# An expert stage's weight conversion: four experts moved into the layer before it, five cut into pieces beside the shared expert's tiles

## The chip, the cores and the metric

The kernel runs on one core of a Trainium2 chip. The metric is the device time of one execution in microseconds (us). Engines are named as in the profile: PE is the matrix engine (PEld its weight loads), DVE the vector engine, ACT the scalar engine, POOL GpSimd, SP the engine that issues most DMAs.

## The reference, cut to what matters

The program runs two transformer-like layers. This change lies in the middle of the first one: a low-rank conditional layer, and behind it a mixture of eight experts with one shared expert, on 2048 tokens of 256 features.

```python
# low-rank layer: a matrix for each of 4 samples
h = gelu(layernorm(cond) @ w1 + b1); xw = h @ w2 + b2          # w2 is 256 x 4096
x_a, x_b = split(xw); layer = base + einsum('bdr,bkr->bdk', x_a, x_b)
x = x + einsum('btc,bco->bto', x, layer)
# experts: top 2 of 8 for each token, and a shared one for all
top_w, sel = top_k(softmax(x @ gate_w.T), 2)
y_e = gelu(x @ W1[e] + b1[e]) @ W2[e] + b2[e]                  # W1[e] 256 x 1024, W2[e] 1024 x 256
out = sum_e combine[:, e] * y_e + gelu(x @ sW1 + sb1) @ sW2 + sb2
```

## The kernel before

`low_rank_layer` (L1390) is a chain. SP loads the small operands, the 4 MB matrix `w2` and the rows `b2` and `base`; one semaphore counts them all, and DVE waits for all five before it writes `aeT` (L1445). PE then multiplies by `w1` and `w2` (L1484), DVE adds the bias row by row (`b2`, L1448), SP sends the result to DRAM and back in another layout (L1427, L1429), PE forms the four matrices (L1491), DVE adds `base` (L1452), and PE applies them to the tokens (L1498) while DVE adds the result (L1456). DVE and ACT are mostly free here. An all-engine barrier ends the layer.

`expert_stream` (L1553) works through 16 tiles of 128 tokens of the shared expert (n from 0 to 15) and then 39 slot tiles of routed rows (n from 16). `hidden(n)` is 48 products with the first weight matrix (L1691), ACT applies the gelu in two halves (L1809) and writes the fp16 half of the result (L1814), DVE writes the rest of it (L1963, called h2 below), and `output` is 48 more products (L1704; L1715 in the slot tiles). Products run in fp16 with each fp32 operand as two parts, so weights have to be converted: **a conversion** of one expert is a search for the largest magnitude of its two matrices (`find_tops`, L1828), a transposition and a spread by PE with two small DVE steps between (`reduce_tops`, L1835), ten one-column DVE steps (`scales`, L1842 to L1852), then ACT's first parts (`part1`, L1773, two instructions) and DVE's second parts (`part2`, L1858, two instructions). Number 0 is the shared expert, numbers 1 to 7 are experts, number 8 is expert 0, which takes over the shared expert's memory at the end. Parts of a number overwrite the raw weights of the number before it, and that sets the order.

Before the change the weights are loaded when the stage begins. Number 0 is converted before the first tile, with all the routing (`route`) between its scales and its part2 on DVE; numbers 1 to 8 are converted at the end of each odd tile, each as one block. In tiles 0 to 7 PE also turns two tiles of token rows (`turn_rows`, L1669), ACT copies them out (`copy_rows`, L1780) and POOL scatters them to slots in DRAM. `x_ps` is one buffer: the second turn waits for the first copy, and `hidden` stands behind it in PE's queue. The slot tiles are read from DRAM by SP, behind the late load of expert 0 (number 8), which waits for the eighth part2. The first slot tile's `hidden(16)` waits for all conversions.

Everything before the low-rank layer and after `hidden(16)` computes what it computed. Each engine runs its own queue in the order of the code; the barriers and semaphores do the rest.

Of the kernel before, what the change touches and what calls it, by code (L numbers as in the profile page):

```python
# [7 lines left out]
F32 = mybir.dt.float32  # L8
# [1378 lines left out]
LOWS = FC + 3  # L1387


def low_rank_layer(nc, K, io, scratch, x1T, x2T):  # L1390

    ident, ones = K
    with ExitStack() as ctx:
        ph = Phase(nc, ctx, "lora")
        (ph.loaded, ph.cond_loaded, ph.dve_step, ph.asked, ph.answered, ph.pe_done, ph.act_done, ph.biased, ph.stored,
         ph.factors, ph.layer_ready) = ph.semaphores(
            "loaded", "cond_loaded", "dve_step", "asked", "answered", "pe_done", "act_done", "biased", "stored", "factors",
            "layer_ready")
# [7 lines left out]
        w2 = ph.sb("w2", [P, DC, 2 * R * D])  # L1406
        b2 = ph.sb("b2", [B, 2 * R * D])
        aeT = ph.sb("aeT", [P, DC, B])
        hT = ph.sb("hT", [P, DC, B])
        ab = ph.sb("ab", [R, B, 2, D])  # L1410
        base = ph.sb("base", [P, DC, D])
        layer = ph.sb("layer", [P, B, DC, D])
        pst = ph.ps("mix", [P, 8, 512])
        with nc.Block() as block:
            @block.sync
            def _(sp):
# [5 lines left out]
                sp.dma_start(w2[:, :, :], io["L0_cond2_w2_R"].rearrange("(c p) n -> p c n", p=P)).then_inc(ph.loaded, 16)  # L1422
                sp.dma_start(b2[:, :], rows(io["L0_cond2_b2_R"], B)).then_inc(ph.loaded, 16)
                sp.dma_start(base[:, :, :], io["L0_cond2_base_layer"].rearrange("(c p) n -> p c n", p=P)
                             ).then_inc(ph.loaded, 16)
                sp.wait_ge(ph.biased, 8)
                sp.dma_start(scratch, b2[:, :]).then_inc(ph.stored, 16)  # L1427
                sp.wait_ge(ph.stored, 16)
                sp.dma_start(ab[:, :, :, :], scratch.rearrange("b (k r d) -> r b k d", k=2, r=R)).then_inc(ph.factors, 16)  # L1429

            @block.vector
            def _(dve):
# [11 lines left out]
                dve.wait_ge(ph.loaded, 16 * 5)  # L1444
                step(dve.tensor_copy(aeT[:, :, :], pst[:, 0, 0:DC * B].rearrange("p (c b) -> p c b", b=B)))  # L1445
                for g in range(8):
                    dve.wait_ge(ph.pe_done, 3 + g)
                    dve.tensor_tensor(b2[:, g * 512:(g + 1) * 512], pst[0:B, g, :], b2[:, g * 512:(g + 1) * 512], ALU.add  # L1448
                                      ).then_inc(ph.biased, 1)
                for b in range(B):  # L1450
# [3 lines left out]
                for b in range(B):  # L1454
# [98 lines left out]
def expert_stream(nc, ph, in_flight, io, ident, ones, comb, slots, pairs, rows_sent, outs_sent, scan, linear, x1T, x2T):  # L1553

    ALL = NT + SLOT_TILES
    with ExitStack() as inner:
# [59 lines left out]
        def raw(x):  # L1616
            at = 1 + x if x < E else E
            return memory[:, at, :].rearrange("p (l n) -> p l n", l=2)
# [1404 lines left out]
```

## Time and profile before

| | us |
|---|---|
| three runs | 3948.97, 3959.83, 3960.59 (median 3959.83) |
| the profiled execution | 3957.2 |
| its span | 3955.5 |
| low-rank layer, 1457 to 1526 | 69 |
| expert stage before its first `hidden`, 1526 to 1567 | 41 |
| tiles 0 to 15 of the shared expert, 1567 to 1766 | 199 |
| slot tiles, 1766 to about 2059 | 293 |

Times of the trace are from the span's start. A row of the view by windows gives a stretch and its length, busy time and instruction count of PE, PEld, DVE, ACT and POOL, then the clock that was granted to PE as a share of 2.4 GHz (0.50 is 1.2 GHz), and the DMA share and rate. A row of the view in order of time gives start, duration, engine, line, what is written and read, and in brackets the idle time ahead of it and what ended it.

### The profile page before, as it was taken

The page shows a single profiled execution, that of the slowest core. Times are in us where ns is not written, and L with a number is a line of the kernel's source. Part 1 is how long each engine was busy: PE and PEld are TensorE (multiplying, and loading weights), DVE is VectorE, ACT ScalarE, POOL GpSimd, SP SyncE. Part 2 cuts the span into 40 slices and gives each one's busy share as a digit, 9 for nine tenths or more (in the row PEclk, how much of TensorE's full clock was granted, in tenths as well). Part 3 has the DMA queues.
Part 4 walks back from the last instruction along what each step waited for, and adds up shares of the span by engine and source line. Part 5 has one row for each costly group of instructions (what it writes and reads, how often), then busy time and mean ns, then how long its engine had stood idle before and what let it go on. Part 6 is the DMA issues. An engine that isn't in the chain of part 4 may idle for free. (4 is left out here: it accounts for less than half of the span.)

```text
span 3955.5 us, 110154 instructions
## 1 busy us (share of the span) xinstructions
PE 3366.3 (85%) x44400; PEld 2183.8 (55%) x44400; DVE 2097.2 (53%) x8270; ACT 1513.6 (38%) x4247; POOL 621.6 (16%) x361
## 2 busy tenths in 40 slices
PE   7896764899999966669986788899999999999899
PEld 3322441222333223557763344479999899999566
DVE  6314453555555515653337544447777777777554
ACT  3465541455454521656652211232222222222222
POOL 0000000567666731401110000000000000000000
PEclk8678886999999977789997899965555555555999
DMA  1000003000000015001111000100000000000000
GB/s 65 1 1 11 1 0 106 1 1 1 1 1 1 1 49 182 34 28 38 37 58 39 25 0 0 53 3 4 4 4 4 5 4 4 4 4 4 6 8 8
DMA packets 53361, 79.47 MB, mean 20 GB/s; under 512 B 11862, under 2 KB 43307, under 8 KB 51980
## 3 DMA queue, kind: packets, MB, share of 16 engines
q1 hardware_dynamic: 49040, 61.76, 4.7%
q0 software_dynamic: 3408, 9.34, 0.7%
q8 instruction: 349, 5.72, 0.6%
q10 hardware_dynamic: 436, 1.59, 0.1%
q14 instruction: 128, 1.05, 0.1%
HBM read 56.01 MB, written 16.67 MB: 18 GB/s over the span
## 5 line engine op out<-in xcount | busy, mean ns | idle before, releaser
L1303 DVE TENSOR_REDUCE diff_mx<-diff_m_ps 128x1 f32<-128x512 f32 x512 | 329.9, 686 | 353.6 <-PE diff_m_ps L1158 353.6
L2644 PE MATMUL gru_sums<-gru_take,gru_u 128*128 128x4 f16 x12288 | 479.2, 167 | 4.7 <-issue 3.9
L2644 PE MATMUL gru_sums<-gru_keep,gru_u 128*128 128x4 f16 x12288 | 471.3, 166 | 1.5
L2644 PEld LDWEIGHTS gru_sums<-gru_take,gru_u 128*128 128x128 f16 x12288 | 432.0, 105 | 4.9 <-issue 4.0
L2644 PEld LDWEIGHTS gru_sums<-gru_keep,gru_u 128*128 128x128 f16 x12288 | 410.8, 104 | 16.9 <-issue 1.2
L1260 ACT ACTIVATE diff_probs<-diff_s_ps 128x512 f32<-128x512 f32 x512 | 277.9, 594 | 221.6 <-PE diff_s_ps L1152 220.5
L1152 PE MATMUL diff_s_ps<-diff_qk 32*128 32x512 f32 x1024 | 292.5, 645 | 63.3 <-DVE diff_mx L1303 55.7
L2644 PE MATMUL gru_sums<-gru_rh,gru_u 128*128 128x4 f16 x6144 | 277.6, 170 | 27.5 <-DVE gru_rh L2713 4.3
L1158 PE MATMUL diff_m_ps<-diff_qk 32*128 32x512 f32 x1024 | 294.2, 651 | 6.4 <-DVE diff_mx L1303 6.4
L1349 POOL TENSOR_TENSOR diff_sums<-diff_sums,diff_probs 128x2048 f32<-128x2048 f32 x64 | 289.4, 4522 | 31.4 <-ACT diff_probs L1260 31.1
L2644 PEld LDWEIGHTS gru_sums<-gru_rh,gru_u 128*128 128x128 f16 x6144 | 235.2, 106 | 69.9 <-DVE gru_rh L2713 6.6
L1691 PE MATMUL moe_h_ps<-lin_wout,moe_weights 128*128 128x128 f16 x2640 | 237.2, 237 | 28.2 <-DVE lin_wout L1866 23.9
L2682 ACT ACTIVATE gru_r<-gru_sums 128x8 f32<-128x8 f32 x512 | 91.0, 178 | 431.5 <-PE gru_sums L2644 431.5
L2743 POOL COPY stream_b<-gru_h 128x512 f32 x8 | 8.8, 1105 | 1456.4 <-DVE gru_h L2731 1456.4
L1691 PEld LDWEIGHTS moe_h_ps<-lin_wout,moe_weights 128*128 (+1 forms) x2640 | 196.9, 105 | 68.7 <-issue 22.7
L1152 PEld LDWEIGHTS diff_s_ps<-diff_qk 32*128 32x128 f32 x1024 | 80.5, 185 | 206.6 <-ACT diff_probs L1260 112.2
L1345 POOL TENSOR_TENSOR diff_sums<-diff_probs 128x2048 f32<-128x2048 f32 x32 | 145.2, 4537 | 303.8 <-ACT diff_probs L1260 303.8
L1179 PE MATMUL diff_mix<-diff_xn,diff_wqk 128*128 128x512 f32 x256 | 131.3, 637 | 42.3 <-ACT diff_xn L1244 41.3
L2696 DVE COPY gru_sums<-gru_gx 128x24 f32 (+1 forms) x514 | 103.6, 202 | 110.4 <-PE gru_sums L2636 40.6
L2690 ACT ACTIVATE gru_hh<-gru_sums 128x8 f32<-128x8 f32 x512 | 91.1, 178 | 179.6 <-PE gru_sums L2644 179.6
L1809 ACT ACTIVATE lin_wqkv<-moe_h_ps,moe_table 128x128 f32<-128x128 f32 x312 | 117.0, 454 | 82.5 <-PE moe_h_ps L1691 82.5
L655 ACT ACTIVATE hyp_probs<-hyp_s_ps 128x1024 f32<-128x1024 f32 x128 | 124.0, 1021 | 61.8 <-PE hyp_s_ps L616 59.2
(474 smaller groups left out, 5728.3 us busy)
## 6 DMA issues: line engine op xcount, KB each, us to landing
moe_weights<-in_L_ffn_W SPq DMA_DIRECT2D x16, 1024.0 KB, 12.8
expert_slots<-diff_blank SPq DMA_DIRECT2D x1, 5031.0 KB
stream_a<-expert_slots SPq DMA_DIRECT2D x39, 129.0 KB, 2.0
lora_w<-in_L_cond_w_R SPq DMA_DIRECT2D x1, 4096.0 KB
moe_both<-expert_pairs SPq DMA_DIRECT2D x4, 1024.0 KB, 9.6
stream_b<-in_x SPq DMA_DIRECT2D x4, 512.0 KB, 10.3
hyp_wf<-in_L_cond_w_f SPq DMA_DIRECT2D x2, 1024.0 KB, 8.4
stream_b<-in_xT SPq DMA_DIRECT2D x1, 2048.0 KB, 13.3
```

The lines of the kernel that those rows point to most:

```text
L655: act.activation(probs[:, u % RING, 2 * half:2 * half + 2, :], s_ps[:, n % SLOTS, :, :], ACT.Exp, scale=1.0 / math.sqrt(HD)).then_inc(ph.p ...
L1152: pe.matmul(s_ps[:, (n + hh) % 3, :], k[at:at + 32, kt * P:(kt + 1) * P], q[at:at + 32, :], start=True, stop=True, tile_position=(at, 0)). ...
L1158: pe.matmul(m_ps[:, (m + hh) % 3, :], q[at:at + 32, kt * P:(kt + 1) * P], k[at:at + 32, :], start=True, stop=True, tile_position=(at, 0)). ...
L1179: last = pe.matmul(mix[:, :], wqk[:, kind, c, new % PAIRS * P:(new % PAIRS + 1) * P], xn[:, new // PAIRS % 2, c, :], start=(c == 0), stop= ...
L1260: act.activation(probs[:, kt, 2 * w + hh, :], s_ps[:, n % 3, :], ACT.Exp, scale=1.0 / math.sqrt(HD)).then_inc(ph.probs_ready, 1)
L1303: dve.tensor_reduce(mx[:, i % 2, kt, at:at + 1], m_ps[:, m % 3, :], X_AXIS, ALU.max).then_inc(ph.maxes_ready, 1)
L1345: pool.tensor_tensor(total, probs[:, 0, :, :], probs[:, 1, :, :], ALU.add).then_inc(ph.added, 1)
L1349: pool.tensor_tensor(total, total, probs[:, kt, :, :], ALU.add).then_inc(ph.added, 1)
L1691: last = pe.matmul(h_ps[:, n % 2, m, :], w1(pw, c * FF + m * P, P), xparts[:, n % 2, px, c, :], start=(i == 0 and c == 0), stop=(i == 2 an ...
L1809: act.activation(hf[:, m, :], h_ps[:, n % 2, m, :], ACT.Gelu, bias=low(n)[:, m:m + 1], scale=low(n)[:, FC:FC + 1]).then_inc(ph.gelu_done, 1)
L2644: last = pe.matmul(sums[:, par, g, m * B:(m + 1) * B], part[:, g, c, m * P:(m + 1) * P], state[:, c * B:(c + 1) * B], start=False, stop=(l ...
L2696: dve.tensor_copy(sums[:, par, :, 0:N], gx[:, :, :, t].squeeze(3)).then_inc(ph.inputs_ready, 1)
```

## The change

A class `ExpertWeights` holds the weights' memory, the gate weights, the biases and the found maxima, and is made before the low-rank layer, whose `w2`, `b2`, `layer` and `ab` now lie in the memory of later numbers. `EARLY = 4`: numbers 0 to 3 are loaded behind `base` on SP's queue in the low-rank layer and converted there. Their eight searches stand between DVE's bias additions and the `base` additions, their scale is set while PE applies the first matrix, ACT writes the first parts, and DVE writes the second parts between and behind its four output additions. The waits on loads are split: PE waits for `w1` and for `w2`, DVE for `b2` and `base`. The trip to DRAM and back is issued by ACT. A second barrier's worth of semaphores is cleared at the layer's end.

In the expert stage the first search covers only the tokens and the biases, the ranking stands between it and its reduction, `route` follows tile 0, and the copying of rows runs in tiles 2 to 9. Numbers 4 to 8 are converted at `SCALED_AT = (2, 5, 8, 11, 15)`: the search in two pieces of one matrix behind the halves of the tile before, the scale within the tile, and part1 and part2 as four pieces of one matrix within the tile and the next. Number 8 loads after the part2 of number 7.

```diff
-                sp.wait_ge(ph.biased, 8)
-                sp.dma_start(scratch, b2[:, :]).then_inc(ph.stored, 16)
...
+                for x in range(EARLY):
+                    experts.load(sp, io, x, ph.weights_loaded[x])
...
+                beside = {3: (0, 0), 5: (0, 1), 6: (1, 0), 7: (1, 1)}
+                dve.wait_ge(ph.b2_loaded, 32)
                 for g in range(8):
                     dve.wait_ge(ph.pe_done, 3 + g)
...
+                    if g in beside:
+                        find_tops(*beside[g])
+                for x in range(2, EARLY):
+                    for k in range(2):
+                        find_tops(x, k)
...
+                part2(0)
+                add_out(0)
+                add_out(1)
+                part2(1)
+                add_out(2)
+                add_out(3)
+                for x in range(2, EARLY):
+                    part2(x)
...
+                for x in range(EARLY):
+                    if x >= 1:
+                        act.wait_ge(ph.part2_ready, 2 * x - 1)
+                    for k in range(2):
+                        act.activation(experts.parts(x, 0, k), experts.raw(x)[:, k, :], ACT.Copy, scale=mult[:, x, k:k + 1]
+                                       ).then_inc(ph.part1_ready, 1)
...
+                    if b == 1:
+                        pe.wait_ge(ph.tops_reduced, 1)
+                        pe.matmul(small_ps[:, P:P + 2 * EARLY], ones[0:2 * EARLY, :], diag[:, 1:], start=True, stop=True
+                                  ).then_inc(ph.tops_spread, 1)
...
-                    if n < NT and n % 2 == 1 and n // 2 + 1 < E:
-                        part1(n // 2 + 1)
-                    if n == NT - 1:
-                        part1(E)
+                        if k == 0 and n - 1 in SCALED_AT and n - 1 != SCALED_AT[-1]:
+                            part1(EARLY + SCALED_AT.index(n - 1), 1)
+                    if n in SCALED_AT:
+                        part1(EARLY + SCALED_AT.index(n), 0)
...
+                    if n - 1 in SCALED_AT[:-1]:
+                        part2(EARLY + SCALED_AT.index(n - 1), 0)
+                    if n == NT:
+                        part2(E, 1)
+                    if n in SCALED_AT:
+                        reduce_tops(SCALED_AT.index(n) + 1, 2)
...
-                    if n < NT and n % 2 == 0:
-                        find_tops(n // 2 + 1)
-                    elif n < NT:
-                        scales(n // 2 + 1)
-                        part2(n // 2 + 1)
+                    if n - 1 in SCALED_AT[:-1]:
+                        part2(EARLY + SCALED_AT.index(n - 1), 1)
+                    if n == NT - 1:
+                        part2(E, 0)
```

How the queues stand, first DVE's at the end of the low-rank layer, before (the bias additions, the `base` additions, the output additions):

```order
L1448 TENSOR_TENSOR lora_b<-lora_mix,lora_b 4x512 x8
L1452 TENSOR_TENSOR lora_layer<-lora_mix,lora_base 128x512 x4
L1456 TENSOR_TENSOR stream_a<-lora_mix,stream_b 128x2x512 x4
L1946 TENSOR_REDUCE moe_found<-stream_a 128x1
L1828 TENSOR_REDUCE moe_found<-moe_weights 128x2
```

and now (L1513 adds the bias, L1492 searches, L1522 adds `base`, L1500 writes second parts, L1506 adds the output):

```order
L1513 TENSOR_TENSOR moe_weights<-lora_mix,moe_weights 4x512
L1492 TENSOR_REDUCE lora_found<-moe_weights 128x1 x5
L1522 TENSOR_TENSOR moe_weights<-lora_mix,lora_base 128x512 x4
...
L1531 TENSOR_SCALAR lora_mult<-lora_mult 128x8
L1500 SCALAR_TENSOR_TENSOR moe_weights<-moe_weights,lora_mult 128x2048 x2
L1506 TENSOR_TENSOR stream_a<-lora_mix,stream_b 128x2x512 x2
L1500 SCALAR_TENSOR_TENSOR moe_weights<-moe_weights,lora_mult 128x2048 x2
L1506 TENSOR_TENSOR stream_a<-lora_mix,stream_b 128x2x512 x2
L1500 SCALAR_TENSOR_TENSOR moe_weights<-moe_weights,lora_mult 128x2048 x4
L2037 TENSOR_REDUCE moe_found<-stream_a 128x1
```

Eight searches and eight second parts have come in, four of these behind the last output addition.

Second, DVE's queue in an odd tile of the shared expert, before (`lin_wout` is the token tile's second part, `scan_w` and `lin_proj` are h2, `stream_b` takes the output):

```order
L1866 SCALAR_TENSOR_TENSOR lin_wout<-stream_a,moe_mult,lin_wout 128x256
L1963 SCALAR_TENSOR_TENSOR scan_w<-lin_wqkv,moe_lows,scan_w 128x512 x2
L1835 TENSOR_REDUCE moe_diag<-moe_small_ps 4x1
L1836 TENSOR_SCALAR moe_diag<-ident,moe_diag 4x4
L1874 SCALAR_TENSOR_TENSOR stream_b<-moe_y_ps,moe_lows,stream_b 128x2x128
...
L1852 TENSOR_SCALAR moe_lows<-moe_undo 128x1
L1858 SCALAR_TENSOR_TENSOR moe_weights<-moe_weights,moe_mult 128x2048 x2
L1866 SCALAR_TENSOR_TENSOR lin_wout<-stream_a,moe_mult,lin_wout 128x256
```

and now in tiles 2 and 3:

```order
L1955 SCALAR_TENSOR_TENSOR lin_wout<-stream_a,moe_xmult,lin_wout 128x256
L1921 TENSOR_REDUCE moe_diag<-moe_small_ps 2x1
L1922 TENSOR_SCALAR moe_diag<-ident,moe_diag 2x2
L2061 SCALAR_TENSOR_TENSOR lin_proj<-lin_wqkv,moe_lows,lin_proj 128x512
...
L2061 SCALAR_TENSOR_TENSOR lin_proj<-lin_wqkv,moe_lows,lin_proj 128x512
L1963 SCALAR_TENSOR_TENSOR stream_b<-moe_y_ps,moe_lows,stream_b 128x2x128
L1955 SCALAR_TENSOR_TENSOR lin_wout<-stream_a,moe_xmult,lin_wout 128x256
L1948 SCALAR_TENSOR_TENSOR moe_weights<-moe_weights,moe_mult 128x2048
L2061 SCALAR_TENSOR_TENSOR scan_w<-lin_wqkv,moe_lows,scan_w 128x512 x2
L1963 SCALAR_TENSOR_TENSOR stream_b<-moe_y_ps,moe_lows,stream_b 128x2x128
L1948 SCALAR_TENSOR_TENSOR moe_weights<-moe_weights,moe_mult 128x2048
```

The second parts stand behind a token tile's second part now, one on each side of the next tile's h2, and the reduction stands ahead of h2.

Third, ACT's queue from tile 2 to tile 4, now (L1858 is part1, L1865 copies rows, L1876 is the token tile's first part):

```order
L1858 ACTIVATE moe_weights<-moe_weights,moe_mult 128x2048
L1865 COPY moe_rows_out<-moe_x_ps 128x2x256 x2
L1876 ACTIVATE lin_wout<-stream_a,moe_xmult 128x256
L1896 ACTIVATE lin_wqkv<-moe_h_ps,moe_lows 128x128 x4
L1901 ACTIVATE scan_w<-lin_wqkv,moe_lows 128x512
L1858 ACTIVATE moe_weights<-moe_weights,moe_mult 128x2048
L1896 ACTIVATE lin_wqkv<-moe_h_ps,moe_lows 128x128 x4
L1901 ACTIVATE scan_w<-lin_wqkv,moe_lows 128x512
L1865 COPY moe_rows_out<-moe_x_ps 128x2x256 x2
```

where before both first parts stood together ahead of the copies:

```order
L1773 ACTIVATE moe_weights<-moe_weights,moe_mult 128x2048 x2
L1780 COPY moe_rows_out<-moe_x_ps 128x2x256 x2
L1791 ACTIVATE lin_wout<-stream_a,moe_mult 128x256
L1809 ACTIVATE lin_wqkv<-moe_h_ps,moe_lows 128x128 x4
L1814 ACTIVATE lin_proj<-lin_wqkv,moe_lows 128x512
```

One of the two first parts now stands ahead of the copies, the other between the halves of a gelu.

## Rows read from the trace of the kernel before

**Rows 1.** By windows: PE, PEld, DVE, ACT, POOL busy, clock, DMA share, GB/s.

```profile
1457.00:1526.00 69.00, 40.31 (x90) 16.68 (x90) 15.81 (x25) 1.91 (x4) 0.00 (x0) 0.75 0.20 72
1526.00:1567.00 41.00, 15.93 (x74) 14.80 (x75) 29.61 (x115) 6.27 (x6) 1.54 (x9) 0.54 0.99 345
1593.00:1766.00 173.00, 105.37 (x1440) 99.98 (x1437) 111.72 (x171) 100.57 (x180) 51.15 (x63) 0.81 0.10 35
```

**Rows 2.** PE's waits from 1567 to 1766: total us, times, longest.

```profile
PE moe_x_ps L1669 <- ACT moe_rows_out L1780: 24.6, 8, 5.6
PE moe_h_ps L1691 <- DVE lin_wout L1866: 23.9, 4, 9.5
PE moe_x_ps L1680 <- DMA stream_a<-expert_slots: 13.3, 1, 13.3
```

**Rows 3.** The tile `moe_weights`: instructions of a conversion, duration ns min/median/max.

```profile
L1773 ACT ACTIVATE moe_weights<-moe_weights,moe_mult x18: 1985/1988/2003, 1551.1 to 1758.0; 128x2048 f16<-128x2048 f32 x18
L1858 DVE SCALAR_TENSOR_TENSOR moe_weights<-moe_weights,moe_mult x18: 2343/2350/2354, 1560.7 to 1762.2; 128x2048 f16<-128x2048 f32 x18
L1828 DVE TENSOR_REDUCE moe_found<-moe_weights x9: 4406/4410/4421, 1537.2 to 1743.3; 128x2 f32<-128x4096 f32 x9
```

**Rows 4.** In order of time, the low-rank layer's chain.

```profile
1478.50 15.24 PE L1484 MATMUL lora_mix<-lora_w,lora_hT 128*4 128x512 f32 x32 [0.51 <-ACT lora_hT L1466]
1500.64 7.19 PE L1491 MATMUL lora_mix<-lora_ab 8*128 8x256 f32 x16 [6.90 <-DMA lora_ab<-factor_rows]
1508.61 15.65 PE L1498 MATMUL lora_mix<-stream_b,lora_layer 128*128 128x512 f32 x32 [0.78 <-DVE lora_layer L1452]
1514.00 1.23 DVE L1456 TENSOR_TENSOR stream_a<-lora_mix,stream_b 128x1024 f32<-128x1024 f32 x1 [5.44 <-PE lora_mix L1498]
1524.30 1.23 DVE L1456 TENSOR_TENSOR stream_a<-lora_mix,stream_b 128x1024 f32<-128x1024 f32 x1 [2.21 <-PE lora_mix L1498]
```

**Rows 5.** In order of time, from the expert stage's start to its first tile.

```profile
1527.92 12.84 PE L1722 MATMUL moe_y_ps<-moe_spare,stream_a 128*128 128x8 f32 x64 [3.67 <-DMA moe_spare<-in_L_ffn_gate_w_T]
1547.31 0.09 DVE L1895 MATCH_VALUE_LOAD moe_spare<-moe_spare,lin_wqkv 128x8 f32 x1
1560.08 0.48 DVE L1942 TENSOR_TENSOR lin_wqkv<-moe_spare 128x312 f32<-128x312 f32 x1
1567.22 4.17 PE L1691 MATMUL moe_h_ps<-lin_wout,moe_weights 128*128 128x128 f16 x48
1574.48 0.75 DVE L1963 SCALAR_TENSOR_TENSOR lin_proj<-lin_wqkv,moe_lows,lin_proj 128x512 f16<-128x512 f32 x1 [1.40 <-ACT lin_proj L1814]
```

**Rows 6.** By windows, `hidden` to `hidden`: tiles 2, 3, 12 to 15, and 19.

```profile
1592.70:1601.80 9.10, 8.21 (x102) 7.94 (x100) 6.47 (x7) 6.04 (x13) 6.50 (x8) 0.75 0.17 60
1601.80:1618.10 16.30, 7.72 (x106) 6.73 (x105) 8.84 (x19) 9.82 (x15) 4.80 (x8) 0.78 0.10 33
1704.80:1715.50 10.70, 5.55 (x97) 5.36 (x96) 6.53 (x15) 8.87 (x14) 2.09 (x2) 0.90 0.01 2
1715.50:1724.80 9.30, 8.16 (x99) 7.89 (x99) 8.47 (x12) 4.50 (x11) 0.00 (x0) 0.75 0.00 0
1724.80:1744.20 19.40, 6.06 (x100) 5.83 (x100) 9.17 (x18) 8.52 (x13) 2.09 (x2) 0.73 0.42 136
1744.20:1765.70 21.50, 10.60 (x151) 10.15 (x149) 12.63 (x21) 9.08 (x14) 2.09 (x2) 0.82 0.00 1
1785.40:1792.60 7.20, 7.13 (x74) 5.73 (x73) 2.25 (x5) 4.82 (x11) 0.96 (x1) 1.00 0.13 40
```

**Rows 7.** In order of time, pieces of tile 3: PE, then ACT.

```profile
1601.83 2.84 PE L1691 MATMUL moe_h_ps<-lin_wout,moe_weights 128*128 128x128 f16 x48
1603.69 1.51 ACT L1809 ACTIVATE lin_wqkv<-moe_h_ps,moe_lows 128x128 f32<-128x128 f32 x4 [0.67 <-PE moe_h_ps L1691]
1605.23 0.72 ACT L1814 ACTIVATE scan_w<-lin_wqkv,moe_lows 128x512 f16<-128x512 f32 x1
1613.19 3.89 ACT L1773 ACTIVATE moe_weights<-moe_weights,moe_mult 128x2048 f16<-128x2048 f32 x2 [3.46 <-DVE moe_lows L1852]
```

More of the change, by code:

```diff
@@ L1500, in _ @@
                     last.then_inc(ph.pe_done, 1)
+        in_flight.rejoin()
         ph.rejoin()
@@ L1764, in _, with part1 @@
                 answer = Answers(act, ph.asked, ph.answered)
[L1766 to L1770 removed]
+                def part1(x, layer):
+                    act.wait_ge(ph.scales_ready, x - EARLY + 2)
+                    if EARLY < x < E:
+                        act.wait_ge(ph.part2_ready, 2 * (x - EARLY))
+                    if x == E and layer == 1:
                         act.wait_ge(ph.out_ready, NT)
[L1772 to L1774 removed]
+                    act.activation(parts(x, 0, layer), raw(x)[:, layer, :], ACT.Copy, scale=mult[:, layer:layer + 1]
+                                   ).then_inc(ph.part1_ready, 1)
                 def copy_rows(t):
@@ L1855, in part2 @@
-                def part2(x):
-                    dve.wait_ge(ph.part1_ready, x + 1)
-                    for layer in range(2):
-                        last = dve.scalar_tensor_tensor(out=parts(x, 1, layer), in0=raw(x)[:, layer, :],
-                                                        scalar=mult[:, layer:layer + 1], in1=parts(x, 0, layer),
-                                                        op0=ALU.mult, op1=ALU.subtract)
-                    last.then_inc(ph.part2_ready, 1)
+                    last = dve.tensor_reduce(found[:, layer:layer + 1], raw(x)[:, layer, :], X_AXIS, ALU.max, apply_absolute_value=True)
@@ new lines, in find_tops, with reduce_tops, bounds @@
+                    if layer == 1:
+                        last.then_inc(ph.tops_found, 1)
+                def reduce_tops(k, width):
+                    dve.wait_ge(ph.tops_turned, k + 1)
+                    step(dve.tensor_reduce(diag[0:width, 0:1], small_ps[0:width, 0:P], X_AXIS, ALU.max))
+                    dve.tensor_scalar(diag[0:width, 1:1 + width], ident[0:width, 0:width], diag[0:width, 0:1], None, ALU.mult
+                                      ).then_inc(ph.tops_reduced, 1)
+                def bounds(first, size):
+                    own, tops = lows[:, first:first + size, :], experts.tops[:, first:first + size, :]
+                    product, bound, after = [undo[:, i, 0:size] for i in range(3)]
+                    step(dve.tensor_scalar(product, tops[:, :, 0], highest[:, 0:1], None, ALU.mult))
+                    dve.tensor_scalar(own[:, :, FC], product, PART_TOP ** -2, None, ALU.mult)
+                    step(dve.scalar_tensor_tensor(out=bound, in0=product, scalar=float(D), in1=highest[:, 1 + first:1 + first + size],
+                                                  op0=ALU.mult, op1=ALU.add))
+                    step(dve.reciprocal(product, bound))
+                    dve.tensor_scalar(own[:, :, FC + 1], product, 8 * PART_TOP, None, ALU.mult)
+                    step(dve.tensor_tensor(after, bound, tops[:, :, 1], ALU.mult))
+                    return dve.tensor_scalar(own[:, :, FC + 2], after, PART_TOP ** -2 / 8, None, ALU.mult)
```

340 lines of the change are left out of this document (194 added, 146 removed).

## The prediction

> **What bounds the kernel now.** I read the stages by windows first. In the 173 us from the third tile's first product to the end of the shared expert no engine is full: PE 105, DVE 112, ACT 101 us, at a granted clock of 0.81 [rows 1]. So the stage is a chain of waits, and PE's waits say which: 24.6 us for ACT's row copies, 23.9 us for DVE's second part of the token tile, 13.3 us for the first slot row from DRAM [rows 2]. All three are late because of the conversions. A conversion is 4.41 us of search, 2 x 1.99 of ACT and 2 x 2.35 of DVE [rows 3], and the first parts stand ahead of the copies, the second parts ahead of the next token tile. The reader can see the price in the tile periods: 9.1 us for tile 2 with no block, 16.3 for tile 3 with one; without row copies 10.7 and 9.3; 19.4 and 21.5 at the end [rows 6]. A slot tile takes 7.2 [rows 6]. Ahead of the tiles lie 41 us in which PE is busy 16 and DVE 30 [rows 1], and ahead of these the low-rank layer, where ACT is busy 2 us and DVE 16 of 69 [rows 1]. From `hidden(16)` on nothing changes, so the whole effect is how far 1765.7, its start (end of the last but one row of [rows 6]), moves.
>
> **The change part by part.**
>
> *Low-rank layer, first half.* PE's `w2` products no longer wait for `base`, which can start them a few us before 1478.50 [rows 4]. Against that, DVE searches between the bias additions, 2.2 us a matrix (half of 4.41), which holds the last addition up by some 3 us; and the 8.4 MB of four experts' weights at 345 GB/s [rows 1] need 24 us behind `w2`, so from about 1474 to 1498. The last search then ends at about 1502, before the four matrices are finished (1500.64 + 7.19 = 1507.8 [rows 4]). I take the start of the output products, 1508.61 [rows 4], as unmoved; bounds are -3 (the early start kept) and +5 (the trip to DRAM, 6.9 us of waiting [rows 4], held behind the last of the loads).
>
> The trip is now issued by ACT while SP's loads run. The Trainium skill (DMA: Bandwidth & Descriptors, "Issuing engines are not separate DMA queues") says that DMAs of all issuing engines run on the same 16 DMA engines and interleave, which speaks against moving 8 MB in front of it; under "Queues, rings and completion order" it says that an engine takes turns between queues by packets, so the trip would not wait for the whole load. By the first alone the sum would be 5 us worse, by the second about 1; no row of before has both at once.
>
> *Low-rank layer, second half.* Here DVE becomes the bound. PE's first batch ends 5.4 us after its start (1514.0 [rows 4]); only then comes the spread of the maxima, with three DVE steps some 1.3 us, and ACT's first part 2.0: DVE begins at 1517.3. Its queue then holds eight second parts and four output additions, all serial: 8 x 2.35 + 4 x 1.23 = 23.7 us [rows 3, 4], to 1541.0, where the last addition ended at 1525.5 before [rows 4]. ACT's eight first parts (16 us) run ahead of it. With the second clearing of semaphores, half a us by estimate, **+16**.
>
> *Front of the expert stage.* From 1526.26 to the first product took 41.0 us [rows 1, 5]. Gone from it are the search, the conversion and the routing of number 0. What is left is a chain: PE's gate products, 12.8 us [rows 5], which DVE never had to wait for before and now does; ranking, sixteen small instructions like the 0.09 of [rows 5] and a few more, 1.6 by estimate; reduction, spread and ten small steps, 3.4 (ACT waited 3.46 for such a set in tile 3 [rows 7]); first and second part of the token tile, 1.0; waits between engines 0.4. That is 19.2, so **-21.8**. Bounds: 17 if the clock of the gate products rises (0.54 mean in this stretch [rows 1]), 23 if each handover costs more.
>
> *Tiles 0 and 1.* Tile 0 takes 8.0 us to its last h2 (1567.22 to 1575.2 [rows 5]). Then DVE runs the routing, 13.3 us (1547.31 to 1560.56 [rows 5]), before the second part of tile 2. So `hidden(2)` starts 21.8 us after `hidden(0)`, against 25.5 (1567.2 to 1592.7 [rows 5, 6]): **-4**. The routing is not hidden here: PE's two other products take 6 of its 13 us.
>
> *Tiles 2 to 15.* Three kinds. (a) A tile in which a conversion's scale is set (2, 5, 8 with row copies). From `hidden`: products 2.84 and again 2.84 [rows 7], turning, reduction, spread and the scale 3.2 (most of the 3.46 [rows 7]), an h2 in between 0.75 [rows 5], then ACT's first part 2.0 [rows 3], then copy and turn about 1.1, and `hidden` of the next tile may start: 12.7, with a cold clock 13.5. Before it was 16.3 [rows 6]. (b) The tile behind it: first half product 1.5 to 2.5, two gelu halves of 1.51 + 0.72 [rows 7] with the other first part, 2.0, between them, copy and turn 1.1: 9.5. (c) The third: the same without the 2.0, 7.5 to 8.4 by the parts, below the 9.1 of tile 2 [rows 6], which ran at clock 0.75; I take 8. DVE's search of 2 x 2.2 and second parts of 2 x 2.35 stand between h2's that are early, and 3 tiles hold 31 us for some 20 us of DVE work, so they hide; if they don't, each costs its length. Tiles 2 to 7 are thus 2 x 31 = 62, tile 8 13.5, tile 9 6.2 (`hidden(10)` has no copy ahead of it).
>
> Tiles 10 to 14 have no copies and one conversion. Before, two tiles with one conversion took 20.0 (10.7 + 9.3 [rows 6]); a plain one is at least the 5.7 of its products and near the slot tile's 7.2. I take 40 for the five: four plain at 7.2 and 11 for tile 11. The jump of 19.4 before `hidden(15)` was the slot row queued behind the late load, which was issued only after the eighth part2 in tile 13. Now the load is issued in tile 12, two tiles earlier, so this wait ends by itself. Tile 15 is a tile of kind (a) with a second part more: 12.7 + 2.35, less copy and turn, 14 (before 21.5 [rows 6]). Sum: 62 + 13.5 + 6.2 + 40 + 14 = 136, against 173.0: **-37**. The last piece of number 8 now falls into slot tile 16, 2.0 on ACT and 2.35 on DVE; the slot tiles are PE-bound (7.13 of 7.2 [rows 6]), so the next tile's products cover it, at most +2; I take +0.5.
>
> *Sum.* 16 - 21.8 - 4 - 37 + 0.5 = **-46**. Against the profiled execution's own 3957.2 (its span is 3955.5; it lies 2.6 under the median of the three runs) that is **3911**.
>
> **The rivals.**
>
> *Conversions half exposed.* If a conversion in pieces costs what the block cost above a plain tile, 16.3 - 9.1 = 7.2 [rows 6], then eight tiles at 9.1, six at 7.2 and five conversions at 7.2 are 152, and the sum is 16 - 21.8 - 4 - 21 + 0.5 = -30: 3927. For it: every new piece adds a wait, and behind the waiting instruction on DVE stands an h2 for which PE waits. Against it: the pieces are half as long.
>
> *Wholly exposed: slower.* The reduction now stands ahead of h2 in DVE's queue, waits for PE's turning behind the output products, and these wait for the h2 of the tile before. If that knot makes all of a conversion serial (4.41 + 3.2 + 3.98 + 4.7 = 16.3 [rows 3], the 3.2 as above) on top of 9.1 for each of fourteen tiles, the tiles are 127 + 81 = 208, +35, and the sum 16 - 21.8 - 4 + 35 + 0.5 = +26: 3983. It decides from about 11 us a conversion, where 127 + 55 = 182 eats the other 9.3 us of gain. Against it: in tile 3 before, a conversion wholly in line, search included, showed 7.2.
>
> *Warm clock.* With shorter waits PE may keep 1.00 instead of 0.81 [rows 1]. `hidden` took 4.2 us in tile 0 and 2.84 in tile 3 [rows 5, 7]; with two thirds of my cold allowances gone, some 10 us: 3901.
>
> *Not what it says.* The order of the instructions shows the pieces where the change puts them, so I give this nothing.
>
> **How the numbers follow.** The forecast 0.70, half exposed 0.14, warm 0.11, wholly exposed 0.05. The range has to leave out 0.2: from 3896, the warm case with the better bounds of the first two parts, to 3934, the half exposed case with the worse bounds (+5 and +4, less 2). A measurement of this kernel can tell 0.3%, 12 us, from no change, so faster means under 3948. Forecast, warm and nearly all of half exposed are faster: 0.92; same 0.04, slower 0.04.
>
> **What would show it.** In the profile after: the low-rank layer's last output addition near 1532 with four second parts behind it, ending near 1541; the first `hidden` 19 to 20 us after the stage's first instruction; `hidden(2)` about 22 us later; three-tile periods near 31 with copies; `hidden(15)` to `hidden(16)` near 14 and no wait for a slot row over 5 us; slot tiles still 7.2. Wrong would be: PE's trip wait over 10 us in the low-rank layer (loads in the way), PE waiting over 3 us for `lin_wout` in tiles without copies (pieces exposed), or slot tiles that have slowed.

## The result and the profile after

The changed kernel took 3917.6 us (median of 3900.3, 3915.1, 3920.2 and 3927.2). Its ratio to the kernel before is 0.990, 95% interval 0.986 to 0.993. The forecast was 3911, faster, with a range of 3896 to 3934. The profiled execution took 3920.2 us, its span is 3918.1. In the traces the start of `hidden(16)`, measured from the first product of the low-rank layer, moved from 302.5 to 265.6 us, that is by -37 where the sum said -46. So the time and its sign were right, and two terms of the sum were clearly too good.

The view by windows, whose columns are those of [rows 1], with the low-rank layer, the expert stage up to `hidden(2)`, and the tiles from there to `hidden(16)`:

```profile
1463.00:1546.00 83.00, 45.14 (x93) 18.19 (x93) 49.46 (x38) 17.29 (x11) 0.00 (x0) 0.71 0.45 154
1546.00:1587.70 41.70, 27.60 (x219) 26.55 (x219) 22.90 (x114) 14.25 (x29) 3.82 (x11) 0.66 0.59 206
1587.70:1728.60 140.90, 103.55 (x1439) 98.50 (x1439) 88.33 (x138) 91.75 (x177) 65.03 (x78) 0.86 0.15 49
```

The last row answers to the third of [rows 1]: PE has the same products, 104 us, but they take 141 us and not 173, and DVE and ACT have shed 23 and 9 us of work. Conversion work is found in the first row instead, where DVE is now busy 49 us and ACT 17, for 16 and 2 in the first of [rows 1].

PE's waits from 1560 to 1729, total, times and longest, which answer to [rows 2]:

```profile
PE moe_x_ps L1753 <- ACT moe_rows_out L1865: 20.2, 8, 4.0
PE moe_h_ps L1775 <- DVE lin_wout L1955: 8.6, 3, 4.5
PE moe_y_ps L1788 <- DVE scan_w L2061: 3.0, 2, 2.6
PE moe_x_ps L1764 <- DMA stream_a<-expert_slots: 2.6, 1, 2.6
```

The wait for DVE's token tile fell from 23.9 to 8.6 us, the wait for the slot row from 13.3 to 2.6. The wait for ACT's row copies is nearly what it was, 20.2 for 24.6, although fewer first parts stand ahead of the copies (e2 comes back to this).

PE in order of time (start, duration, engine, line, written and read, idle time ahead): `w2` products, four matrices, first output batch, spread of the maxima, last two output batches of the low-rank layer; below it DVE: the first two second parts, the last addition, the last four second parts, the first search and the copy of the gates in the expert stage.

```profile
1473.66 15.91 PE L1584 MATMUL lora_mix<-moe_weights,lora_hT 128*4 128x512 f32 x32 [8.06 <-DMA moe_weights<-in_L_cond_w_R]
1501.70 7.19 PE L1591 MATMUL lora_mix<-moe_weights 8*128 8x256 f32 x16 [12.12 <-DMA moe_weights<-factor_rows]
...
1509.67 6.48 PE L1604 MATMUL lora_mix<-stream_b,moe_weights 128*128 128x512 f32 x8 [0.48 <-DVE moe_weights L1522]
1516.09 0.38 PE L1599 MATMUL lora_small<-lora_diag,ones 8*128 8x8 f32 x2
...
1525.06 9.05 PE L1604 MATMUL lora_mix<-stream_b,moe_weights 128*128 128x512 f32 x16 [4.96 <-DVE stream_a L1506]
...
1519.26 4.61 DVE L1500 SCALAR_TENSOR_TENSOR moe_weights<-moe_weights,lora_mult 128x2048 f16<-128x2048 f32 x2 [2.14 <-ACT moe_weights L1562]
...
1534.15 1.22 DVE L1506 TENSOR_TENSOR stream_a<-lora_mix,stream_b 128x1024 f32<-128x1024 f32 x1 [2.21 <-PE lora_mix L1604]
1535.29 9.25 DVE L1500 SCALAR_TENSOR_TENSOR moe_weights<-moe_weights,lora_mult 128x2048 f16<-128x2048 f32 x4
1546.18 4.42 DVE L2037 TENSOR_REDUCE moe_found<-stream_a 128x1 f32<-128x4096 f32 x1 [1.63 <-PEq L126]
...
1560.01 0.29 DVE L1979 COPY lin_wqkv<-moe_y_ps 128x128 f32<-128x128 f32 x1 [8.90 <-PE moe_y_ps L1805]
```

Against [rows 4] the `w2` products start 4.8 us earlier, but two things take this back: the searches between the bias additions, behind which the store is issued 2.9 us after the last of these products (0.7 before), and the trip to DRAM, which is 3 us longer. PE's wait ahead of the four matrices is 12.1 us for 6.9. From 1516 DVE's serial chain sets the end, as forecast. In the expert stage DVE waits 8.9 us for the gate products, which it did not do before [rows 5].

The starts of `hidden` for tiles 0 and 1 (one row), 2 to 5, 10, 15 and 16, which answer to [rows 5, 6]:

```profile
1565.71 7.52 PE L1775 MATMUL moe_h_ps<-lin_wout,moe_weights 128*128 128x128 f16 x96 [2.87 <-DVE lin_wout L1955]
1587.75 4.10 PE L1775 MATMUL moe_h_ps<-lin_wout,moe_weights 128*128 128x128 f16 x48 [4.46 <-DVE lin_wout L1955]
1600.52 4.53 PE L1775 MATMUL moe_h_ps<-lin_wout,moe_weights 128*128 128x128 f16 x48
1610.49 4.47 PE L1775 MATMUL moe_h_ps<-lin_wout,moe_weights 128*128 128x128 f16 x48
1620.02 4.31 PE L1775 MATMUL moe_h_ps<-lin_wout,moe_weights 128*128 128x128 f16 x48
...
1672.22 2.84 PE L1775 MATMUL moe_h_ps<-lin_wout,moe_weights 128*128 128x128 f16 x48
...
1712.57 4.47 PE L1775 MATMUL moe_h_ps<-lin_wout,moe_weights 128*128 128x128 f16 x48
1728.61 4.52 PE L1775 MATMUL moe_h_ps<-lin_wout,moe_weights 128*128 128x128 f16 x48 [0.44 <-issue]
```

The first three-tile period, 2 to 5, is 12.8 + 10.0 + 9.5.

### The profile page after: what moved, and what is told of

It reads as the page before. It is cut to its first block and busy times, and to the rows that moved or that the text cites. A ratio compares the mean times of both kernels' runs of the same rounds, so it can differ in the third digit from the quotient of the medians.

```text
span 3918.1 us, 110117 instructions
## 1 busy us (share of the span) xinstructions
PE 3363.2 (86%) x44394; PEld 2179.8 (56%) x44394; DVE 2096.0 (53%) x8237; ACT 1513.8 (39%) x4247; POOL 628.5 (16%) x361
## 5 line engine op out<-in xcount | busy, mean ns | idle before, releaser
L2748 PE MATMUL gru_sums<-gru_rh,gru_u 128*128 128x4 f16 x6144 | 278.9, 170 | 26.6 <-DVE gru_rh L2817 4.1
```

Of the source, the lines that this page charges most:

```text
L2748: last = pe.matmul(sums[:, par, g, m * B:(m + 1) * B], part[:, g, c, m * P:(m + 1) * P], state[:, c * B:(c + 1) * B], start=False, stop=(l ...
```

## The experiments

One table serves all of them. It gives the length of each stretch in the profiled execution in us: A is the first product of the low-rank layer, S the first instruction of the expert stage, h(n) the start of `hidden(n)`; then the median of the runs and the ratio to the kernel before with its interval.

| kernel | A to S | S to h(0) | h(0) to h(2) | h(2) to h(10) | h(10) to h(16) | A to h(16) | median | ratio |
|---|---|---|---|---|---|---|---|---|
| before | 63.1 | 41.0 | 25.5 | 92.0 | 80.9 | 302.5 | 3959.5 | |
| changed | 83.1 | 19.6 | 22.0 | 84.5 | 56.4 | 265.6 | 3917.6 | 0.990 (0.986 to 0.993) |
| changed, again (e9) | 81.1 | 19.5 | 22.0 | 83.9 | 56.3 | 262.8 | 3906.9 | 0.990 (0.987 to 0.993) |
| e1 whole blocks | 82.3 | 19.5 | 22.2 | 91.8 | 61.2 | 277.1 | 3933.2 | 0.995 (0.992 to 0.998) |
| e2 row turns | 83.1 | 19.5 | 22.3 | 74.2 | 55.5 | 254.6 | 3910.3 | 0.988 (0.984 to 0.992) |
| e3 early spread | 75.8 | 19.5 | 22.3 | 85.0 | 56.6 | 259.2 | 3905.3 | 0.989 (0.986 to 0.993) |
| e4 gate products | 81.3 | 10.2 | 21.9 | 85.5 | 53.3 | 252.2 | 3913.9 | 0.990 (0.986 to 0.994) |
| e5 undisturbed trip | 93.2 | 19.5 | 22.1 | 84.6 | 56.8 | 276.1 | 3922.7 | 0.993 (0.989 to 0.996) |
| e6 three early | 75.2 | 19.5 | 21.9 | 89.9 | 57.1 | 263.7 | 3924.2 | 0.992 (0.988 to 0.995) |
| e7 tile 10 | 83.2 | 19.5 | 22.0 | 87.1 | 51.8 | 263.7 | 3925.1 | 0.993 (0.990 to 0.996) |
| e8 four edits | 76.6 | 10.2 | 22.0 | 74.2 | 55.5 | 238.5 | 3893.1 | 0.984 (0.980 to 0.988) |
| e10 three edits | 76.6 | 10.2 | 22.0 | 73.7 | 56.7 | 239.2 | 3901.2 | 0.987 (0.983 to 0.992) |

The medians move by several us between runs of one kernel, so edits worth less than 15 us are judged by the stretch that they touch, and the medians decide only between large ones. Each stretch comes from one trace; e9 shows how far that goes.

**e1: what the pieces are worth.** The conversions of numbers 4 to 8 become whole blocks again; the four early ones stay. On DVE (ACT and PE alike):

```diff
+                    if n in SCALED_AT:
+                        reduce_tops(SCALED_AT.index(n) + 1, 2)
...
                     if n >= 1:
                         take_out(n - 1)
...
+                    if n + 1 in SCALED_AT:
+                        for k in range(2):
+                            find_tops(EARLY + SCALED_AT.index(n + 1), k)
+                    if n in SCALED_AT:
+                        scales(EARLY + SCALED_AT.index(n))
+                        for k in range(2):
+                            part2(EARLY + SCALED_AT.index(n), k)
```

> The four early conversions stay; the five others are whole blocks again as in the kernel before (both searches at the end of the tile ahead, scale and both second parts at the end of the tile, both first parts one after the other). Theory (most of the 36 us between hidden(2) and hidden(16) comes from having five conversions there and not nine, and from the earlier slot load, little from the pieces): three tiles with row copies cost 16.3 + 9.1 + 9.1 = 34.5 by the tile periods of the kernel before, where the pieces took 12.8 + 10.0 + 9.5 = 32.3, so +2.2 for each of three conversions, some +3 for each of the two others: hidden(2) to hidden(16) about 153 us for 140.9, and the whole about 12 us longer than the changed kernel, near 3930 us. Rival (the pieces carry the gain: a block costs its 16 us of serial work): five times 16 less what the pieces cost, hidden(2) to hidden(16) 165 to 173 us, the whole near 3945 us or above. Second rival (pieces are worth nothing): 141 us, the whole unchanged within 3 us. The low-rank layer and the front are as in the changed kernel in all three.

From `hidden(2)` to `hidden(16)` it took 153.0 us, as the theory said. In order of time, `hidden(2)`, (5), (6) and (16):

```profile
1572.51 4.48 PE L1775 MATMUL moe_h_ps<-lin_wout,moe_weights 128*128 128x128 f16 x48 [4.06 <-DVE lin_wout L1951]
...
1606.20 2.84 PE L1775 MATMUL moe_h_ps<-lin_wout,moe_weights 128*128 128x128 f16 x48
1623.14 4.79 PE L1775 MATMUL moe_h_ps<-lin_wout,moe_weights 128*128 128x128 f16 x48
...
1725.53 4.82 PE L1775 MATMUL moe_h_ps<-lin_wout,moe_weights 128*128 128x128 f16 x48 [6.53 <-DVE lin_wout L1951]
```

A tile with a block costs 16.9 us (1606.2 to 1623.1), like the 16.3 of [rows 6]. The pieces are worth 12 of the 32 us that this stretch gained; among the 12 is the half of number 8's parts that only pieces let fall behind `hidden(16)`. The other 20 are left by subtraction for the smaller number of conversions (five, where the kernel before had seven in this stretch, not the nine of the expectation) and for the earlier late load, less what two more tiles with row copies cost. No run separates these.

**e2: is PE's wait for ACT's row copies on the path?** The second row turn goes to the bank of the maxima.

```diff
...
-                    if t >= 1:
-                        pe.wait_ge(ph.rows_copied, t)
+                    if t >= 2:
+                        pe.wait_ge(ph.rows_copied, t - 1)
+                    into = x_ps if t % 2 == 0 else small_ps
+                    if t % 2:
+                        pe.wait_ge(ph.scales_ready, 1 + sum(m < t // 2 + 2 for m in SCALED_AT))
...
```

> The second of the two row turns that PE makes ahead of a tile goes into the other bank (that of the maxima), so that PE no longer waits between the two for ACT's row copy. In the changed kernel PE waits 20.2 us in eight places for these copies. Theory (these waits stand on the path of the tiles with copies, half of each): ACT's first gelu of a tile starts 1 to 1.5 us earlier in each of eight tiles, hidden(2) to hidden(10) 8 to 12 us shorter than its 84.5 us (1587.75 to 1672.22). Rival (ACT's own queue sets the period; PE's wait is only the place where it shows): PE's wait moves from the copies to h2 of the tile before, and the same stretch stays within 3 us of 84.5.

`hidden(2)` to `hidden(10)` fell from 84.5 to 74.2 us: the theory, and about half of the wait, as it said. The three longest of PE's waits from 1580 to 1720:

```profile
PE moe_small_ps L1748 <- DVE moe_diag L1927: 9.2, 5, 3.9
PE moe_y_ps L1793 <- DVE lin_proj L2066: 7.0, 4, 3.2
PE moe_y_ps L1793 <- DVE scan_w L2066: 6.4, 4, 2.6
```

The copies are gone from the whole list. What PE waits for now is DVE's maxima and its h2.

**e3: does DVE's chain set the end of the low-rank layer?** One number changes on PE.

```diff
-                    if b == 1:
+                    if b == 0:
                         pe.wait_ge(ph.tops_reduced, 1)
```

> In the low-rank layer PE spreads the maxima ahead of its first output batch instead of behind it. Theory (DVE's chain of second parts and additions sets the end of the layer, and it begins only when the scales are there): in the changed kernel DVE begins its second parts at 1519.3 and ends at 1544.5; now it begins near 1514, and the layer ends 4 to 5 us earlier, with the same 25 us from the first second part to the last. Rival (PE's output batches and the waits of the additions for them set it): DVE begins earlier but waits for the batches; the end moves by less than 2 us.

DVE in order of time: the first second parts, the last four, and the expert stage's first search.

```profile
1491.84 4.62 DVE L1500 SCALAR_TENSOR_TENSOR moe_weights<-moe_weights,lora_mult 128x2048 f16<-128x2048 f32 x2 [2.14 <-ACT moe_weights L1562]
...
1506.91 9.25 DVE L1500 SCALAR_TENSOR_TENSOR moe_weights<-moe_weights,lora_mult 128x2048 f16<-128x2048 f32 x4
1517.80 4.42 DVE L2037 TENSOR_REDUCE moe_found<-stream_a 128x1 f32<-128x4096 f32 x1 [1.63 <-PEq L126]
```

From the first second part to the end of the last it takes 24.3 us (25.3 in the changed kernel), and A to S is 7.3 shorter than in the changed kernel, 5.3 shorter than in its second execution. The start of this chain sets the end: the theory, somewhat larger than the 4 to 5 us expected.

**e4: do the gate products set the front?** They move into the tail of the low-rank layer.

```diff
...
+                pe.wait_ge(ph.small_loaded, 64)
+                for t in range(NT):
+                    if t % (NT // B) == 0:
+                        pe.wait_ge(ph.layer_ready, B + t // (NT // B) + 1)
+                    for c in range(DC):
+                        pe.matmul(pst[:, 6, t * E:(t + 1) * E], x2T[:, c, t * P:(t + 1) * P], experts.wg[:, c, :], ...
...
```

> PE's 32 small gate products move from the start of the expert stage into the tail of the low-rank layer, each quarter behind its output addition, where PE has no other work; DVE copies their 128 columns out at the end of that layer. Theory (the gate products set the front: DVE waited 8.9 us for them ahead of the ranking): the stage's first instruction to hidden(0) falls from 19.6 to 10.5 to 11.5 us, the low-rank layer's end moves by at most 0.5 us, together -8 us. Rival (they only move their length: PE's last quarter ends behind DVE's last second part): the low-rank layer ends 4 us or more later and half of the gain is gone. Second rival (another chain of the front was as long): hidden(0) within 3 us of 19.6.

PE's gate products, DVE's first search of the expert stage, and `hidden(0)`:

```profile
1530.16 9.31 PE L1615 MATMUL lora_mix<-moe_wg,stream_a 128*128 128x8 f32 x64
...
1542.60 4.42 DVE L2040 TENSOR_REDUCE moe_found<-stream_a 128x1 f32<-128x4096 f32 x1 [1.65 <-PEq L126]
...
1552.81 8.38 PE L1785 MATMUL moe_h_ps<-lin_wout,moe_weights 128*128 128x128 f16 x96 [2.87 <-DVE lin_wout L1960]
```

The front takes 10.2 us for 19.6, and the products end 3 us before the stage begins: the gate products were the bound, and they cost nothing in the tail (A to S is 81.3 us, between the changed kernel's two executions). That `hidden(10)` to `hidden(16)` is 3 us shorter here too was not expected; the part on tiles 2 to 15 says where it lies.

**e5: why was the trip longer?** The loads of numbers 2 and 3 wait until the factors are back.

```diff
                 for x in range(EARLY):
+                    if x == 2:
+                        sp.wait_ge(ph.factors, 16)
```

> The loads of the third and fourth early expert wait until the factors are back from DRAM, so that the trip runs with no other transfer beside it. Theory (the trip was 3 us longer than in the kernel before, 9.2 for 6.2 us from the issue of the store to the first product, because loads of about 380 GB/s run beside it): the trip falls to 6.0 to 6.5 us and PE's wait ahead of these products from 12.1 to about 9. Rival (it is longer because ACT issues it and not SP, or because the source lies in another tensor): it stays at 9 us. Either way the two last searches then wait for their loads and stand ahead of the layer's additions on DVE, so that the whole becomes 5 to 10 us longer than the changed kernel; that part decides nothing.

By windows, from the issue of the store to the first product: the changed kernel, then e5, then the kernel before.

```profile
1492.50:1501.70 9.20, 0.00 (x1) 0.00 (x1) 7.05 (x4) 0.00 (x0) 0.00 (x0) 0.63 0.67 230
```
```profile
1481.80:1488.00 6.20, 0.00 (x0) 0.00 (x0) 2.18 (x1) 0.00 (x0) 0.00 (x0) 0.68 0.12 21
```
```profile
1494.50:1500.60 6.10, 0.00 (x0) 0.00 (x0) 0.00 (x0) 0.00 (x0) 0.00 (x0) 0.81 0.12 21
```

Without the 230 GB/s beside it the trip is what it was, though ACT issues it, and PE's wait is 9.1 us, as expected. The two late searches make A to S 10.1 us longer. In all kernels with four early loads running it took 6.8 to 9.2 us; in e6, whose three loads had ended, 6.2. So the price of the loads was 0.7 to 3.0 us.

**e6: the price of a conversion in either place.** `EARLY = 3`, and pieces behind tiles 2, 4, 6, 8, 11 and 15.

> Three experts are converted early in place of four, and six in pieces, behind tiles 2, 4, 6, 8, 11 and 15. This prices one conversion in either place. Theory (early costs DVE's 4.7 us of second parts, in the tiles a conversion in pieces costs about 5): the low-rank layer ends 4.5 to 5 us earlier; hidden(2) to hidden(10), 84.5 us in the changed kernel, becomes 89 to 91; the whole is the same within 3 us. Rival (the early place is cheaper, the pieces cost 8 us or more a conversion with row copies): 4 us or more longer. Second rival (the pieces are hidden, only the kinds of tile change places): 4 us or more shorter.

`hidden(2)` to `hidden(10)` is 89.9 us, 5.4 more, and A to S 7.9 less, of which 3.0 are the undisturbed trip and the rest the 4.7 of two second parts. From A to `hidden(16)` it is 263.7 where the changed kernel had 265.6 and 262.8. By the traces the fourth early conversion brings nothing and costs nothing: the theory. The median misses its "same within 3 us": it lies 6.6 us above the changed kernel's first and 17.3 above its second. But the runs also differ in their mean granted clock, and at an equal one they agree: at 0.788 three runs of e6 took 3919.9, 3922.4 and 3928.8 us, two of the changed kernel 3920.1 and 3921.9.

**e7: is the late load still on the path?** The fourth piecewise conversion moves to tile 10.

> The fourth conversion in pieces moves one tile up (tile 10 for 11), so that its last second part, which releases the late load of 2 MB, comes a tile earlier. Theory (the late load is still on the path: in the changed kernel DVE waits 3.1 us for it in tile 14 ahead of an h2, and PE for that): DVE's wait goes, hidden(10) to hidden(16), 56.4 us, becomes 52 to 54. Rival (the load was covered by the waits for ACT and PE around it): 56.4 within 1 us.

DVE's waits from `hidden(10)` to `hidden(16)` in the changed kernel, third row, show the load; in e7 there is no such row, and the slot row is gone from PE's waits too.

```profile
DVE lin_proj L2061 <- ACT lin_proj L1901: 5.3, 2, 2.8
DVE scan_w L2061 <- ACT scan_w L1901: 3.5, 2, 3.3
DVE moe_found L1915 <- DMA moe_weights<-in_L_ffn_W: 3.1, 1, 3.1
```

`hidden(10)` to `hidden(16)` fell from 56.4 to 51.8 us, and 4.0 of this lie in the two tiles behind the load (tile 14 takes 5.6 for 8.4, tile 15 14.8 for 16.0), so the load was on the path. But the search now stands in a tile with row copies, and `hidden(2)` to `hidden(10)` rose by 2.6. Of 4.6 us 2.0 are left, within what two executions of one kernel differ here, so the move as a whole is not shown to pay.

**e8 and e10: the edits together,** with and without tile 10.

> The changed kernel with the spread ahead of the first output batch, the gate products in the low-rank layer's tail, the second row turn in the other bank and the fourth conversion at tile 10. The single edits took 6.7 us off the low-rank layer's tail, 9.4 off the front (and 1.2 in the tail), 10.3 off hidden(2) to hidden(10); 3 are expected of the last. Theory (they lie in stretches that follow each other): about -29 us against the changed kernel, near 3888 us, hidden(0) 10.2 us after the stage's first instruction, hidden(2) to hidden(16) 126 to 128. Rival (the tail of the low-rank layer now holds gate products that end behind DVE's shorter chain): 3 to 4 us of it are lost there.

> The three larger edits together, with the fourth conversion at tile 11 again. Theory (tile 10 took back in the tiles with copies what it gave behind them: 87.1 for 84.5 us and 51.8 for 56.4): without it hidden(2) to hidden(16) is 129 to 131 us, as with it (129.6), first w2 product to hidden(16) 226 to 229, and the total is that of the four edits within 5 us, near 3893. Rival (the late load comes back onto the path, 3 us of DVE's wait and PE's behind it): 133 us and a total 3 to 5 us longer.

In order of time, e8's gate products, `hidden(0)`, (2) and (16):

```profile
1509.58 11.08 PE L1615 MATMUL lora_mix<-moe_wg,stream_a 128*128 128x8 f32 x64
1532.89 7.14 PE L1790 MATMUL moe_h_ps<-lin_wout,moe_weights 128*128 128x128 f16 x96 [2.88 <-DVE lin_wout L1965]
1554.92 5.30 PE L1790 MATMUL moe_h_ps<-lin_wout,moe_weights 128*128 128x128 f16 x48 [4.11 <-DVE lin_wout L1965]
...
1684.55 4.47 PE L1790 MATMUL moe_h_ps<-lin_wout,moe_weights 128*128 128x128 f16 x48 [0.48 <-issue]
```

From A to `hidden(16)` they take 238.5 and 239.2 us, 24 to 27 less than the changed kernel's two executions. DVE waits only 0.6 us for the gate products in the tail. `hidden(2)` to `hidden(16)` is 129.6, above the 126 to 128 expected: beside the row turns tile 10 brought nothing (130.4 without it, inside the 129 to 131 expected). Both beat the changed kernel in the trace. In the median e8 does so by 24.6 us against its first runs and 13.8 against its second, e10 by 16.5 and 5.8, and e10 lies 8.1 above e8 where 5 was the limit expected. The medians of six runs are too uncertain to size this. At an equal mean granted clock, 0.789, the runs of e8 and e10 took 3895.6 to 3898.9 us, those of the changed kernel 3913.9 and 3927.2, which agrees with the traces.

**e9: the changed kernel again.**

> The changed kernel itself once more, beside the kernel before and the next kernel. It gives the common level: its four first runs lay between 3900 and 3927 us. Theory: the stage times are properties of the program, so hidden(2) to hidden(16) is 140.9 us within 1, the first w2 product to hidden(16) 255 within 2, and a different total comes from other stages; the median lies within 8 us of 3917.6. Rival: the stage itself varies from execution to execution by several us, and the single-edit comparisons of one trace each are worth no more than that.

`hidden(2)` to `hidden(16)` was 140.2 us (140.9) and A to `hidden(16)` 262.8 (265.6), of which 1.5 are a shorter trip. The median, 3906.9, lies 11 under the first; over all sixteen runs it is 3911.3. So a stretch is good to about 1 us, the low-rank layer to 2, and the total moved for reasons that lie elsewhere (below). From the first `w2` product to `hidden(16)` it was 251.3 us for 255. The theory's 2 us for that and its 8 for the median were each a little too narrow.

## Why the prediction was right, and where it was not

*What bounds the kernel.* Right: a chain of waits, and shortening it moved the end. That no engine is full still holds (PE 104 of 141 us). One reading was too simple: all three of PE's waits were put down to the conversions. Of the wait for ACT's row copies 20.2 us are left, and e2 takes 10.3 us off its stretch with a second bank, without touching a conversion.

*Low-rank layer, first half.* Taken as unmoved; the output products start at 1509.7 for 1508.6, within the bounds. Of the two prices weighed for the trip, neither 5 nor 1 us was met in the first execution: it was 3.0, and e5 shows that the loads are the cause. A sign of being wrong that the prediction named did come: PE waits over 10 us for the trip, 12.1 and in e9 10.6. Of the 5.2 us more than before, 2.2 are the searches and 3 the loads, and the earlier `w2` products pay for most of it. The last search ended at 1505.6 and not near 1502, still ahead of the matrices' end.

*Low-rank layer, second half.* Forecast +16, measured +19.9. The mechanism held (e3). The term was mis-sized: DVE began at 1519.3 and not 1517.3, because the matrices came a us later and the first batch took 6.5 us, at a granted clock of 0.56, and not 5.4 [rows 4], at 0.69; and the chain took 25.3 us for 23.7, as DVE waits 2.2 us for PE's last batch, a row that stood in [rows 4] and was not carried into the sum. In the second execution (e9), with a shorter trip and a first batch of 5.5 us, the term was +18.

*Front.* 19.2 forecast, 19.6 measured, with the gate products as its longest link (e4): 13.8 us for the 12.8 taken, and the links behind them a little shorter than taken.

*Tiles 0 and 1.* 21.8 forecast, 22.0 measured; `route` is exposed, and PE waits 4.46 us behind it.

*Tiles 2 to 15.* 136 forecast, 140.9 measured. The kinds of tile stood: (a) 12.8, 13.3, 14.0 for 13.5; (b) 10.0 twice for 9.5; (c) 9.5 and 7.7 for 8 (the parts printed for it give 7.1 to 8.1, not 7.5 to 8.4); five tiles from 10 on 40.4 for 40. Too good were tile 9, 7.2 for 6.2, and tile 15, 16.0 for 14; the tiles with copies give the rest. The step that failed is "this wait ends by itself": the late load was still late. It was not issued two tiles earlier, but one by the prediction's own numbers (12 for 13). In the trace it was issued 1.5 us before `hidden(14)`, where it had been 10.3 us behind it. First the kernel before, whose `hidden(14)` starts at 1724.87, then the changed one, where it starts at 1704.21:

```profile
1735.18 0.37 SPq L1634 DMA_DIRECT2D moe_weights<-in_L_ffn_W  x1
```
```profile
1702.73 0.37 SPq L1419 DMA_DIRECT2D moe_weights<-in_L_ffn_W  x1
```

The late load cost DVE 3.1 us in tile 14 and PE 2.6 for the slot row. Behind this wait `hidden(15)` took 4.47 us at a granted clock of 0.61. In e2, e4, e7, e8 and e10, where the wait was 1.9 us or less, it took 2.84 us (granted clock 1.00 in e4), and tile 15 took 14.4 to 14.8. That points to a second price of the late load, most of the 2 us by which tile 15 was missed; no run changes the wait alone. Tiles 14 and 15 also hold most of the 3 us that e4 gained there. First the slot row's turn in the changed kernel, whose `hidden(15)` is shown above, then both in e10:

```profile
1712.30 0.44 PE L1764 MATMUL moe_x_ps<-ident,stream_a 128*128 128x128 f32 x2 [2.57 <-DMA stream_a<-expert_slots]
```
```profile
1674.14 0.44 PE L1779 MATMUL moe_x_ps<-ident,stream_a 128*128 128x128 f32 x2 [1.88 <-DMA stream_a<-expert_slots]
1674.42 2.84 PE L1790 MATMUL moe_h_ps<-lin_wout,moe_weights 128*128 128x128 f16 x48
```

*Slot tile 16.* +0.5 forecast, nothing measured: from `hidden(16)` to the end of the span it is 2189.5 us for 2189.8.

*The rivals.* "Half exposed" set the tiles at 152 us; that is what whole blocks gave (153.0 in e1), so the pieces are what kept that rival away. "Wholly exposed" would have shown 208. "Warm clock" did not come: the clock granted between `hidden(2)` and `hidden(16)` rose only from 0.81 to 0.86, and `hidden` still took 4.1 to 5.2 us in half of the tiles.

*The sum.* The four terms that came out worse (3.9, 0.4, 0.2 and 4.9 us) make the -46 a -37; in the second execution it was -40. The forecast of the total fared better than its sum: the medians fell by 42 and 47 us, and over all sixteen runs the median is 3911.3. That is luck: nothing in the changed stretches accounts for more than the 37 to 40, and ahead of them the executions differ by tens of us (last section).

## What to carry to other kernels

Work that is moved out of a crowded stage into an idle one lands on the serial chain of the engine that does it there, and costs its full length once that engine becomes the bound: here four early conversions made the low-rank layer 20 us longer, against some 45 saved behind it without the pieces (21 in the front, 4 in tiles 0 and 1, 20 in tiles 2 to 15), in which the moved routing and the earlier late load have a share that no run separates. The fourth already broke even (e6). After such a move look for what was never late before, as the gate products here, the spread of the maxima or the second row turn: three small edits of that kind gave back another 24 to 26 us in the trace (e10). A load whose release hangs on the last step of a pipeline is to be followed to its landing, not only to its issue.

## What the runs showed of the hardware that was not expected

The runs of one kernel spread over 1% (3893.7 to 3932.2 us in e9), and most of it does not come from the changed part. The two profiled executions of the changed kernel differ by 26.6 us in span and by 26.8 at A. Over all twelve traces A lies between 1436 and 1472 us, while from `hidden(16)` to the end it is 2185 to 2194. By windows, the first 200 us of the one and of the other:

```profile
0.00:200.00 200.00, 155.25 (x546) 66.58 (x546) 94.41 (x207) 80.97 (x132) 4.78 (x8) 0.76 0.09 33
```
```profile
0.00:200.00 200.00, 155.60 (x578) 70.23 (x578) 95.05 (x208) 84.81 (x136) 4.77 (x8) 0.80 0.09 33
```

The faster one was granted 0.80 of the clock there and 0.76 was granted to the slower, and it has run 32 more products by the same time. Over the sixteen runs of the changed kernel the time goes with the mean granted clock, from 3929.9 us at 0.786 to 3893.7 at 0.796. The traces of the kernel before and of the changed kernel were both granted 0.76 in their first 200 us and have A at 1463.2 and 1463.0, so the -37 compares like with like. What decides the clock at the start of an execution stays open.

A small load can hold the engine that issues it: the fourth of ACT's issues of gate weights and biases took 7.81 us (7.2 to 8.2 in all eleven traces with this code), the first three 0.38 to 0.72.

```profile
1462.21 0.72 ACTq L1411 DMA_DIRECT2D moe_lows<-in_L_ffn_b_T  x1
1462.96 7.81 ACTq L1412 DMA_DIRECT2D moe_lows<-in_L_ffn_b_T  x1
1470.86 1.28 ACT L1551 ACT_TABLE_LOAD   x1 [9.40 <-issue]
```

ACT's table load and gelu stand behind it, and the `w2` matrix landed only a us later, so it was hidden here by little. Why the issue was held is not shown; one of SP's issues of an expert's weights beside it took 11.02 us.
